# Loads of the maxima rows issued by ScalarE, smaller attention and MLP steps, and a new table of turns

**Profile.** The page is one execution under the profiler, slowest core; times in us unless marked ns, Lnnn a source line. Parts: engine busy times, 40 slices in busy tenths (PEclk is TensorE's granted clock), DMA queues, the critical chain, the costliest instruction groups (busy, mean ns, idle before and its releaser), DMA issues.

```text
span 727.6 us, 15301 instructions
## 1 busy us (share of the span) xinstructions
PE 627.8 (86%) x5200; PEld 467.2 (64%) x5200; DVE 480.0 (66%) x2185; ACT 395.5 (54%) x965; POOL 154.6 (21%) x213
## 2 busy tenths in 40 slices
PE   2497988999999999999998999999999989979586
PEld 2274756676676767677776767676776767657344
DVE  4313568586776767686867767676868677674653
ACT  2053463847464665748474646648484746556142
POOL 6012030312222221302222212213022222111000
PEclk8588899999999999999999999999999999999678
DMA  5906152433414161433335151524334341501100
GB/s 140 326 8 146 41 120 80 105 98 89 119 45 121 48 154 55 121 86 107 102 82 127 36 129 48 150 59 114 94 101 108 85 118 35 136 25 32 49 9 29
DMA packets 74077, 66.84 MB, mean 92 GB/s; under 512 B 38913, under 2 KB 65041, under 8 KB 71057
## 3 DMA queue, kind: packets, MB, share of 16 engines
q1 hardware_dynamic: 74000, 65.88, 34.9%
HBM read 49.14 MB, written 15.99 MB: 90 GB/s over the span
## 4 chain that ended last, share of the span: by engine, by line
PE 43%; DVE 34%; issue 8%; ACT 7%; DMA 4%; POOL 2%; SPq 0%; DVEq 0%; ACTq 0%; POOLq 0%
DVE m L952 10%; DVE masked L1015 8%; PE bank_b L588 8%; PE bank_a L464 8%; PE bank_b L464 7%; PE bank_c L644 4%; ACT L825 2%; DVE p L1033 2%; PE bank_a L543 2%; ACT up L825 2%; PE bank_c L634 2%; PE bank_c L620 2%; DVE m L1015 1%; POOL rs L1165 1%; DVE m L1080 1%
## 5 line engine op out<-in xcount | busy, mean ns | idle before, releaser
L1015 DVE CUSTOM_DVE_ANT_0 masked<-bank_c,m_l 128x128 f32<-128x128 f32 x512 | 112.7, 289 | 13.5 <-issue 13.5
L1033 DVE TENSOR_TENSOR p<-bank_c,m_s 128x512 f32<-128x512 f32 x128 | 86.3, 685 | 31.5 <-PE bank_c L634 30.8
L952 DVE TENSOR_REDUCE m<-bank_a 128x2 f32<-128x512 f32 x128 | 80.2, 681 | 17.7 <-PE bank_a L515 17.7
L797 ACT ACTIVATE p<-bank_a 128x512 f32<-128x512 f32 x128 | 65.5, 611 | 45.9 <-PE bank_a L532 45.6
L843 ACT ACTIVATE p<-p 128x512 f32<-128x512 f32 x128 | 75.7, 625 | 14.1 <-DVE p L1033 13.3
L588 PE MATMUL bank_b<-w_down,up 128*128 128x256 f32 x256 | 61.4, 383 | 3.0 <-ACT up L825 2.9
L515 PE MATMUL bank_a<-k0s,q0s 97*128 97x256 bf16 x256 | 43.3, 288 | 23.7 <-DMA k0s<-k0d 14.3
L464 PEld LDWEIGHTS bank_b<-n_t,w_up 128*128 128x128 f32 x512 | 61.1, 196 | 2.2 <-ACT n_t L818 1.1
L464 PE MATMUL bank_b<-n_t,w_up 128*128 128x128 f32 x512 | 62.4, 280 | 0.0
L620 PE MATMUL bank_c<-k1s,q1s 72*128 72x128 bf16 x512 | 50.1, 227 | 12.5 <-DVE m L1015 10.1
L588 PEld LDWEIGHTS bank_b<-w_down,up 128*128 128x128 f32 x256 | 47.3, 190 | 17.2 <-ACT up L825 8.8
(11 more groups left out here) (164 smaller groups left out, 1298.3 us busy)
## 6 DMA issues: line engine op xcount, KB each, us to landing
q1s<-q1d SPq DMA_DIRECT2D x48, 192.0 KB
k0d<-k0p SPq DMA_DIRECT2D x16, 384.0 KB, 2.8
k0s<-k0d SPq DMA_DIRECT2D x16, 384.0 KB, 4.3
h_t<-in_both_t SPq DMA_DIRECT2D x16, 256.0 KB, 2.7
k0s<-k0d SPq DMA_DIRECT2D x16, 256.0 KB, 5.1
q0d<-q0p SPq DMA_DIRECT2D x16, 192.0 KB, 2.3
q0s<-q0d SPq DMA_DIRECT2D x16, 192.0 KB, 2.8
q1d<-q1p SPq DMA_DIRECT2D x16, 192.0 KB, 2.3
```

The source lines that it names most:

```text
L797: act.activation(p0[:, s, 4 * g:4 * g + 4, :].rearrange("p h q -> p (h q)"), tile("a", u, k)[:, :], ACT.Exp, scale=1.0 / D0).then_inc(read ...
L952: dve.tensor_reduce(m0[:, 2 * n:2 * n + 2], tile("a", u, A_S + n)[:, :].rearrange("p (h n) -> p h n", h=2), AX_X, ALU.max, negate=True).th ...
L1015: ins = dve.tensor_tensor_reduce(masked[:, PLACE["c", u, C_S + n] % BANKS["c"], g, :], tile("c", u, C_S + n)[:, g * P:(g + 1) * P], m_l[:, ...
L1033: dve.tensor_tensor(p1[:, n * G1:(n + 1) * G1, :], tile("c", u, C_ST + n)[:, :].rearrange("p (g s) -> p g s", g=G1), m_s[:, u % SLOTS, :]. ...
```

**Starting point.**

| | before |
|---|---|
| time, median of 3 | 730.95 us |
| profiled execution, its own time | 729.43 us |
| its span | 727.6 us |
| TensorE matmuls busy | 627.8 us (86%), 5200 |
| VectorE busy | 480.0 us (66%), 2185 |
| ScalarE busy | 395.5 us (54%), 965 |
| GpSimd busy | 154.6 us (21%), 213 |
| mean granted TensorE clock | 0.946 |

**Task.**

```python
def layer0(x, latents, mask):            # x: context rows, latents: the kernel's x, 16 heads of 16
    h = concat([x, latents]); q = latents @ q_w + q_b; kmat, v = split(h @ kv_w + kv_b)
    p = softmax(where(mask, q @ kmat.T / 16, -inf))
    n = rmsnorm(p @ v @ out_w + out_b + latents, postnorm_w)
    return gelu(n @ mlp_w1 + mlp_b1) @ mlp_w2 + mlp_b2 + latents
def layer1(x, ctx, mask):                # 32 query heads of 8 over 8 key heads
    p = softmax((x @ Wq + bq) @ (ctx @ Wk + bk).T / sqrt(8) + mask)
    return layernorm(p @ (ctx @ Wv + bv) @ Wo + bo + x) * gamma + beta
def layer2(x, ctx):                      # attention over the 256 columns, 16 channels
    return v(ctx) @ softmax(q(x).T @ k(ctx)).T + x
def layer3(x, ctx):                      # one head, 128 context rows
    p = softmax((x @ w_q.T) @ (ctx @ w_k.T).T / 16)
    return x + alpha * (p @ (ctx @ w_v.T) @ w_o.T)
```

**Patch.** The loads of m0t and m1t into the stacked queries are issued by ScalarE in place of SyncE. a_attend becomes four steps of one head group (8 matmuls), each waiting for its own exponentials, and c_attend two halves. The MLP of layer 0 goes in four steps of two blocks in place of two of four, so it fills four bank tiles and not two. Three semaphores mark the last step of each. The table of turns is another one, with unit offsets some 10,006 apart where they were some 9,971. A turn's place among those of other units is its number modulo that distance: with the old table c_out (29530) falls among the a_scores of the unit three behind, at about 9,620.

```diff
-B_KV, B_NT, B_UP, B_DOWN, B_XT, B_Q, B_V = 0, 1, 2, 4, 5, 6, 7
+B_KV, B_NT, B_UP, B_DOWN, B_XT, B_Q, B_V = 0, 1, 2, 6, 7, 8, 9
...
-    0, 9960, 19904, 29903, 39877, 49832, 59768, 69793, 79769, 89746, 99692, 109676, 119663, 129646, 139641,
+    0, 9966, 19978, 30010, 39984, 49998, 60035, 70052, 80059, 90072, 100045, 110061, 120089, 130090, 140074,
...
-    ("a_project", (0,), dict(pe=2998, act=3679, dve=3737, pool=2603)),
-    ("a_project", (1,), dict(pe=4078, act=3844, pool=4318)),
...
-    ("a_gather", (), dict(sp=7256)),
...
-    ("a_scores", (7,), dict(pe=9277, dve=9352)),
-    ("a_split", (), dict(dve=9374)),
-    ("a_maxima", (), dict(pe=10314, dve=9624, sp=9756)),
...
-    ("a_weights", (0,), dict(pe=10947, act=10903)),
...
-    ("b_keys", (), dict(pe=12187, act=12183)),
...
-    ("a_attend", (), dict(pe=12437, act=12356)),
...
-    ("b_up", (0,), dict(pe=15380, act=15380)),
-    ("b_up", (1,), dict(pe=15428, act=15423)),
-    ("b_down", (0,), dict(pe=16069)),
-    ("b_down", (1,), dict(pe=16270)),
...
-    ("b_stack", (), dict(dve=17811, pool=17934, sp=17814)),
...
-    ("c_scores", (0,), dict(pe=20691, dve=20722)),
...
-    ("c_scores", (7,), dict(pe=22586, dve=22669)),
...
-    ("c_maxima", (), dict(pe=23347, dve=23372, sp=23508)),
-    ("c_weights", (0,), dict(pe=24499, act=24409, dve=24499)),
...
-    ("c_weights", (7,), dict(pe=26951, act=26951, dve=27408)),
-    ("c_attend", (), dict(pe=27727, act=27727)),
...
-    ("c_out", (), dict(pe=29530, dve=29632)),
...
-    ("d_load", (), dict(sp=31416)),
...
-    ("d_query", (), dict(pe=32721, act=32725)),
...
-    ("d_x", (), dict(pe=39342, act=39506)),
-    ("d_text_scores", (), dict(pe=39621, act=39637, dve=39895)),
-    ("d_context_values", (), dict(pe=40425, act=40628)),
-    ("d_text", (), dict(pe=44164, dve=43996)),
-    ("d_output", (), dict(pe=47017, dve=47636, sp=47487)),
+    ("a_project", (0,), dict(pe=8426, act=8516, dve=3002, pool=8633)),
...
+    ("a_project", (1,), dict(pe=9377, act=9466, pool=9732)),
...
+    ("a_gather", (), dict(sp=12049)),
...
+    ("a_scores", (7,), dict(pe=14380, dve=14273)),
+    ("a_split", (), dict(dve=14421)),
+    ("b_keys", (), dict(pe=14449, act=14436)),
+    ("a_maxima", (), dict(pe=15100, act=15100, dve=14580)),
...
+    ("a_weights", (0,), dict(pe=15965, act=15965)),
...
+    ("a_attend", (0,), dict(pe=17270)),
...
+    ("a_attend", (1,), dict(pe=18162)),
...
+    ("a_attend", (2,), dict(pe=18205)),
+    ("a_attend", (3,), dict(pe=18348, act=18348)),
...
+    ("b_up", (0,), dict(pe=20545, act=20605)),
+    ("b_up", (1,), dict(pe=20732, act=20630)),
+    ("b_up", (2,), dict(pe=20775, act=20775)),
+    ("b_up", (3,), dict(pe=20905, act=20797)),
+    ("b_down", (0,), dict(pe=21222)),
+    ("b_down", (1,), dict(pe=21365)),
...
+    ("b_down", (2,), dict(pe=21642)),
+    ("b_down", (3,), dict(pe=21731)),
...
+    ("b_stack", (), dict(dve=22606, pool=25008, sp=24956)),
+    ("c_scores", (0,), dict(pe=25497, dve=25497)),
...
+    ("c_scores", (7,), dict(pe=27688, dve=27728)),
...
+    ("c_maxima", (), dict(pe=28818, act=29055, dve=28568)),
+    ("c_weights", (0,), dict(pe=30067, act=29959, dve=29747)),
...
+    ("c_weights", (7,), dict(pe=32157, act=32428, dve=32184)),
+    ("c_attend", (0,), dict(pe=32716)),
+    ("c_attend", (1,), dict(pe=32905, act=33012)),
...
+    ("c_out", (), dict(pe=34636, dve=34499)),
...
+    ("d_load", (), dict(sp=36441)),
+    ("d_query", (), dict(pe=38790, act=38790)),
...
+    ("d_context_values", (), dict(pe=42449, act=42844)),
...
+    ("d_x", (), dict(pe=44511, act=44511)),
+    ("d_text_scores", (), dict(pe=44757, act=45534, dve=44785)),
+    ("d_text", (), dict(pe=46466, dve=47441)),
+    ("d_output", (), dict(pe=48907, dve=49159, sp=49229)),
...
     "a_weights": lambda n: ("a", [A_ST + n]),
-    "a_attend": lambda: ("a", [A_PV]),
+    "a_attend": lambda g: ("a", [A_PV] if g == 0 else []),
     "a_turn": lambda: ("a", [A_OT]),
...
     "c_weights": lambda n: ("c", [C_ST + n]),
-    "c_attend": lambda: ("c", [C_PV]),
+    "c_attend": lambda half: ("c", [C_PV] if half == 0 else []),
     "c_turn": lambda: ("c", [C_TR]),
...
         s_res0, s_resb, s_res1 = signal("s_res0"), signal("s_resb"), signal("s_res1")
+        s_pv0, s_pv1, s_down = signal("s_pv0"), signal("s_pv1"), signal("s_down")
         s_rms, s_exp1, s_ln, s_x2 = signal("s_rms"), signal("s_exp1"), signal("s_ln"), signal("s_x2")
...
-            def a_maxima(u):
-                wait_read(sp, "a", u, A_M)
-                sp.dma_start(q0s[MASK_ROW + 1:R0, u % SLOTS], m0t[:]).then_inc(s_m0_stack, 16)
             def b_load(u):
                 slot = u % SLOTS
-                before_made(sp, "c", u, C_PV, back=SLOTS)
+                before(sp, s_pv1, u - SLOTS + 1)
                 sp.dma_start(m_l[:, slot], mask1[u]).then_inc(s_masks1[slot], 16)
...
-            def c_maxima(u):
-                wait_read(sp, "c", u, C_M)
-                sp.dma_start(q1s[S1:R1, u % SLOTS], m1t[:]).then_inc(s_m1_stack, 16)
             def d_load(u):
...
-            def a_attend(u):
...
+            def a_attend(u, g):
+                wait_read(pe, "a", u, A_ST + 4 + g)
+                if g == 0:
+                    wait_read(pe, "a", u, A_V)
+                    wait_bank(pe, "a", u, A_PV)
+                for s in range(2):
+                    for c in range(4):
+                        mm = pe.matmul(tile("a", u, A_PV)[32 * c:32 * c + 32, g * P:(g + 1) * P], v0[:, u % SLOTS, s, 4 * g + c, :],
+                                       p0[:, s, 4 * g + c, :], start=(s == 0), stop=(s == 1), tile_position=(0, 32 * c))
+                if g == 0:
+                    mm.then_inc(made["a"], 1)
+                if g == 3:
+                    mm.then_inc(s_pv0, 1)
             def a_turn(u):
...
                 wait_bank(pe, "b", u, B_UP + n)
-                for m in range(4 * n, 4 * n + 4):
-                    mm = dense(tile("b", u, B_UP + n)[:, (m % 4) * P:(m % 4 + 1) * P], lambda t: w_up[:, t, m * P:(m + 1) * P], lambda t: n_t[:, t, :])
+                for m in range(2):
+                    mm = dense(tile("b", u, B_UP + n)[:, m * P:(m + 1) * P], lambda t: w_up[:, t, (2 * n + m) * P:(2 * n + m + 1) * P], lambda t: n_t[:, t, :])
                 mm.then_inc(made["b"], 1)
             def b_down_(u, n):
                 wait_read(pe, "b", u, B_UP + n)
-                for m in range(4 * n, 4 * n + 4):
+                for m in (2 * n, 2 * n + 1):
                     mm = pe.matmul(tile("b", u, B_DOWN)[:, 0:H], up[:, m, :], w_down[:, m, :], start=(m == 0), stop=(m == MT - 1))
-                if n == 1:
+                if n == 0:
                     mm.then_inc(made["b"], 1)
+                if n == 3:
+                    mm.then_inc(s_down, 1)
             def b_turn(u):
...
-            def c_attend(u):
...
+            def c_attend(u, half):
+                pe.wait_ge(s_exp1, 8 * u + 4 * half + 4)
+                if half == 0:
+                    wait_read(pe, "b", u, B_V)
+                    wait_bank(pe, "c", u, C_PV)
+                for c in range(4):
+                    kv = 4 * half + c
+                    mm = pe.matmul(tile("c", u, C_PV)[32 * c:32 * c + 32, :], v1[:, u % V_SLOTS, kv, :],
+                                   p1[:, kv * G1:(kv + 1) * G1, :].rearrange("p g q -> p (g q)"), start=(half == 0), stop=(half == 1),
+                                   tile_position=(0, 32 * c))
+                mm.then_inc(made["c"] if half == 0 else s_pv1, 1)
             def c_turn(u):
...
+            def a_maxima(u):
+                wait_read(act, "a", u, A_M)
+                act.dma_start(q0s[MASK_ROW + 1:R0, u % SLOTS], m0t[:]).then_inc(s_m0_stack, 16)
             def a_weights(u, n):
...
-            def a_attend(u):
...
+            def a_attend(u, g):
+                if g < 3:
+                    return
+                act.wait_ge(s_pv0, u + 1)
                 act.activation(o0t[:], tile("a", u, A_PV)[:, :], ACT.Copy).then_inc(read_of("a", u, A_PV), 1)
             def a_join(u):
...
             def b_norm(u):
-                before_made(act, "b", u, B_UP + 1)
+                before_made(act, "b", u, B_UP + 3)
                 wait_made(act, "b", u, B_NT)
             def b_up_(u, n):
-                before_made(act, "b", u, B_DOWN)
+                before(act, s_down, u)
                 wait_made(act, "b", u, B_UP + n)
-                for m in range(4 * n, 4 * n + 4):
-                    ins = act.activation(up[:, m, :], tile("b", u, B_UP + n)[:, (m % 4) * P:(m % 4 + 1) * P], ACT.Gelu_apprx_tanh, bias=b_up[:, m:m + 1])
+                for m in (2 * n, 2 * n + 1):
+                    ins = act.activation(up[:, m, :], tile("b", u, B_UP + n)[:, (m % 2) * P:(m % 2 + 1) * P], ACT.Gelu_apprx_tanh, bias=b_up[:, m:m + 1])
                 ins.then_inc(read_of("b", u, B_UP + n), 1)
             def b_turn(u):
...
+            def c_maxima(u):
+                wait_read(act, "c", u, C_M)
```

(130 more changed lines are left out.)

54 lines of the change are left out of this document (1 added, 53 removed).

**After the run.** Slower: a run takes 7.5% more time than it did.

The changed kernel takes 785.0 us (median of 4 runs, 779.99 to 791.66) against 730.94 us before: ratio 1.0745, 95% interval 1.0664 to 1.0825. It is 54 us slower; 724.2 us had been forecast.

What follows compares the result with a forecast made beforehand. It took TensorE to bound the kernel away from its two ends. Gains of 4.6 + 2.6 + 1.5 less 2 us made 6.7 us off 730.95, so 724.2 us, with 716 to 733 eight times in ten.

Steps and rivals of the forecast that it cites:

- The step that failed: Middle of the kernel: TensorE bound, busy 40.94 of 44 us at full clock; gains only at the ends and in 3 us idle.
- Waits on the MLP's activations: nothing counted: MLP of layer 0: TensorE's waits of 2.9 us in all were taken as mostly unchanged by smaller steps, so 0 us.
- The first term: TensorE's waits for the split maxima before turning them: other work placed ahead takes away half of 9.2 us, 4.6 us.
- The second: Drain: TensorE's one wait for the context load goes, as the value projection moves ahead of c_attend, 2.6 us off.
- The third: Drain: the first half of c_attend, 3.08 us after the last exponential, runs beside the exponentials, 1.5 us off.
- all drain terms: Drain: 2.6 us for the context load plus 1.5 for c_attend, less 2 for VectorE's chain becoming the bound.
- ScalarE's issues at 0.33 us each: ScalarE issuing 32 maxima loads: about 11 us of its time, mostly off the path, priced from one SyncE issue.
- The way to the other side: ScalarE's in-order holds for maxima copies cost TensorE's path 0.4 us each, 13 us over 32, giving 737 us; slower: 0.24.

**Why the prediction was wrong.**

It forecast 724.2 us and the kernel took 785.0. The main cause is that in the middle, which the forecast had declared out of reach of the change, TensorE's time per batch element (a unit) grew from 40.15 to 44.4 us in most units. The cause has two parts: a new wait behind which the granted clock falls, and a unit that is longer even at full clock.

**The step that failed: "the change leaves every matmul in place, so it can win only at the ends and in the 3 us per 44 us in which TensorE idles".** It treated TensorE's time per unit as given and asked only what could be won. It can grow in two ways, and did.

- The order. The new table moved other work away from the first products of the second attention's scores, so that TensorE has nothing for about 1 us in each unit while VectorE reduces the first tile. Behind that wait, the granted clock falls from 2.4 to 1.2 GHz for some 7 us in most units: a unit took 44.4 us with a fall and 41.9 without, 40.15 before. That this wait brings on falls was shown from both sides. With 12 small, useless products a unit put into it and no turn moved, the clock stayed full in the whole middle and the kernel took 764.15 us, 20.9 us less than the changed one. With useless work put beside the wait instead, which left it as it was, 6 falls stayed and the time was 789.69 us. With one number of the old table changed so that the same wait opens in the kernel before, that one took 758.67 us, 25 to 28 us more: some 14 us for the waits themselves, and the rest with 4 falls of the clock where there had been none. It is not the only way to a fall: when the order at this place was put back to the old one, the wait broke up into many of up to 0.8 us, 4 falls stayed, and 779.78 us were measured. Nor did every wait bring one: 10 of 12 did in the changed kernel, 4 of 11 in the old one with the wait put in, and the longest in the changed kernel, 1.24 us, did not. What decides between them stays open. The forecast never priced the clock, though the rows said 1.00 in the middle, and so that it could only fall. The Trainium skill, "TensorE: Matmul & The Clock Gate", section "A second HAM failure mode: psum-queue depth-cycling", tells of a kernel in which TensorE "micro-idles between MM groups frequently enough" that the clock goes back and forth between its two levels. This trace agrees in kind, with 0.95 us busy in 2 us and half clock behind it; here it is one wait of about 1 us in a unit of 44 us, with small products around it.
- The longer unit at full clock: 41.9 for 40.15 us, and 42.4 in the run with the wait filled, which over 15 units is the remaining 27 to 33 us. The matmuls are the same 325 a unit, but TensorE was busy with them for 38.65 us in place of 37.00: leaving every matmul in place did not leave their time in place. "Waits on the MLP's activations: nothing counted" is a term that was put too low as well. Four tiles in three banks made the up projection take 4.21 us for 3.57, of which 0.27 is a wait, and attention products in pieces took 0.54 us more a unit; 1.18 us of 1.78 together. The small steps alone, with the old table, took 756.44 us at full clock, 26 us more, with 20.8 us of waits on the MLP's activations for 2.9. The other 0.6 us is the new order's balance: the wait for the score tiles itself is in it, 0.9 us more a unit, against shorter waits elsewhere. These parts were read from one unit, not isolated.

**The first term, half of the 9.2 us wait for the split maxima.** Right in kind, half in size: it went to 6.8 us, 2.4 us off for 4.6. It won nothing that shows: in the unit read at full clock, TensorE's waits of all kinds are 3.0 us as before.

**The second, 2.6 us for the late context load in the drain.** The wait is gone, as forecast.

**The third, 1.5 us for half of the second attention's products hidden in the drain.** Wrong: both halves lie on the chain, 1.86 + 1.17 us for 3.08. The drain from the last maxima's copy on took 39.4 us for 40.2; so all drain terms together gave 0.8 us, for 2.1 forecast (2.6 + 1.5 - 2).

**ScalarE's issues at 0.33 us each.** The row was that of another load. The maxima loads took 0.73 us each to issue on ScalarE, 32 of them some 23 us. In the changed kernel that is off the path: TensorE waited 2.1 us in all for the two loads. Their issuer did not shorten them: the one load that is waited for in full in the drain took 3.14 us from copy to landing for 2.85. The Trainium skill, "Trainium Kernel Development and Optimization", section "Key Constraints", says that issuing DMAs from several engines "only saves the sequencer's issue time"; this one pair of numbers agrees.

**The way to the other side, ScalarE holding for the copies with its own work behind, 737 us.** Its sign was right and its mechanism is real, but it is not what happened. With the issuing engine alone changed and the old table, TensorE waited 17.6 us for ScalarE's activations and the kernel took 772.55 us. The new table placed the issues so that this wait does not show among TensorE's.

**That each part has its share was not foreseen.** The new table alone gave 792.68 us, both other parts without it 823.87, all together 785.0: the new table takes away much of what the steps and the issue cost with the old one, and costs as much of its own. The clock fell in all three. The shares do not add up, so the 54 us can be divided by mechanism and not by part of the diff: about 21 us for the clock, which filling the wait gave back, and 33 us for the longer unit, fill and end.

**What to carry to other kernels.**

In a kernel that TensorE bounds at full clock, price each new wait of TensorE twice: once for itself, and once for the clock, where other thin work stands beside it; here 1 us of wait cost up to 3.5 us a unit, an estimate from its own length and the 44.4 us of a unit with a fall against 41.9 without. Read the busy time in stretches of a few microseconds, not its average: TensorE was busy for 40.3 of 44 us with the clock falling and 40.9 before, nearly the same. Where tiles rotate in few banks, more and smaller tiles are not free, and a table made for them is to be judged on the chip against the old order in each of its parts.

**What the runs showed of the hardware.**

- Filling a wait with useless products made the kernel faster: 192 more matmuls, 20.9 us less.
- One wait of TensorE of about 1 us, with small products around it, was followed by half the granted clock in 10 of 12 units of one kernel and 4 of 11 of another; where no wait at this place was over 0.8 us, the kernel before, the one with the wait filled and the one with the small steps alone had no fall in the middle, and two others had 4 and 5.
- Units with a fall took 44.4 us and followed one another, each with its fall some 5 us behind the maxima's copy: 10 falls between 120 and 650 us of the changed kernel. In runs with the same wait whose unit at full clock was 42.6 or 43.2 us there were 5 and 6. Why the length of a unit matters was not tested.
- To issue a load of 12 KB into three rows took 0.73 us on ScalarE (0.83 on SyncE), for 0.33 us of the context's 128 KB.
